# A graph layer with gated nodes: fourteen x blocks transposed in the head, node tasks one step further behind

### Which function is being tuned?

```python
em = jnp.concatenate([x[src], x[dst]], axis=-1)
em = jax.nn.relu(layer_norm(em @ msg_w + msg_b, msg_g, msg_beta))
em = em * edge_weights[:, None]
msgs = jax.ops.segment_sum(em, dst, num_segments=num_nodes)
...
messages = msgs / (counts + 1e-08) * valid
gate = jax.nn.sigmoid(x @ gate_w + gate_b)
combined = jnp.concatenate([x, messages], axis=-1)
h_new = jax.nn.relu(layer_norm(combined @ upd_w + upd_b, upd_g, upd_beta))
return gate * h_new + (1.0 - gate) * x
...
x = _layernorm(x + _L0_gnn_ref(x, edge_index, edge_weight, ...), axis=-1)
```

### What was edited?

Fourteen blocks (side 1 of pairs 20 to 33) get their x transposed and copied in the head, in six parts of 3, 2, 3, 1, 3 and 2 blocks, into fourteen tiles of their own; the loads go into tiles that the head does not use yet. Ten and six filler matmuls of TensorE in the head (`keep_busy`) are gone. In their steps these blocks skip `x_transposes` and `xT_of`; their x rows are still loaded for the residual. All node tasks get one more step of lag, the tasks of a step stand in another order on each engine, and the window buffers go from two pairs to three. The core of the diff:

```diff
+AHEAD = (3, 2, 3, 1, 3, 2)
+AHEAD_SIDE = 1
+AHEAD_FIRST = 20
+WINDOWS = 3
...
-        window = [sb(f"window{s}", [P, T * ROW]) for s in range(4)]
+        window = [sb(f"window{s}", [P, T * ROW]) for s in range(2 * WINDOWS)]
...
+        xT_ahead = [sb(f"xT_ahead{s}", [P, 512]) for s in range(n_ahead)]
+        x_ahead = [*y, *hT, *out_rows]
...
+        def is_ahead(k, b):
+            return b == AHEAD_SIDE and AHEAD_FIRST <= k.c < AHEAD_FIRST + n_ahead
+        def ahead_bank(n):
+            return ps_u[:, 512:1024] if n % 2 == 0 else ps_xd[:]
...
         def _(act):
+            def ahead_copies(part):
+                for n in ahead_range(part):
+                    act.wait_ge(ahead_in, n + 1)
+                    nc.scalar.copy(xT_ahead[n][:], ahead_bank(n)).then_inc(ahead_ready, 1)
             def xT_of(k, b):
-                act.wait_ge(x_in, k.at(2, b + 1))
+                if is_ahead(k, b):
+                    return
+                act.wait_ge(x_in, turned_here(k, b) + 1)
...
-            whole_edge(Step(1))
-            to_rstd(Step(2))
+            to_sides(Step(1))
+            ahead_copies(1)
+            to_deviation(Step(1))
+            ahead_copies(2)
+            emT_of(Step(1))
+            to_sides(Step(2))
+            ahead_copies(3)
+            to_deviation(Step(2))
+            ahead_copies(4)
...
         def _(pe):
+            def ahead_transposes(part):
+                for n in ahead_range(part):
+                    slot = n % len(x_ahead)
+                    pe.wait_ge(ahead_loaded[slot], n // len(x_ahead) * 16 + 16)
+                    wait(pe, ahead_ready, n - 1)
+                    for j in range(T):
+                        last = nc.tensor.transpose(tile(ahead_bank(n), j), tile(x_ahead[slot], j), ident)
+                    last.then_inc(ahead_in, 1)
...
-                node(back_transposes, at, 4, 0)
-                node(x_transposes, at, 3, 0)
+                node(x_transposes, at, 4, 0)
+                node(back_transposes, at, 5, 0)
                 edge(dst_transposes, at, 0)
+                edge(src_transposes, at, 0)
                 edge(message_update, at, 1)
-                edge(src_transposes, at, 0)
-                node(first_update, at, 3, 0)
-                node(update_transposes, at, 4, 1)
-                node(other_update, at, 3, 0)
+                node(first_update, at, 4, 0)
+                node(update_transposes, at, 5, 1)
+                node(other_update, at, 4, 0)
...
             message(Step(0))
-            keep_busy(10)
+            ahead_transposes(0)
             message_transposes(Step(0))
...
             message(Step(1))
-            keep_busy(6)
+            ahead_transposes(2)
             message_transposes(Step(1))
...
             rest_of_head()
-            walk(step, 5)
+            ahead_transposes(5)
+            ahead_copied(5)
+            walk(step, 6)
...
         def _(dve):
-                node(residual, at, 4, 1)
+                edge(rows, at, 1)
+                node(residual, at, 5, 0)
+                node(one_hots, at, 4, 1)
+                node(y_halves, at, 5, 0)
+                sums(at, 5, 0)
+                node(result, at, 6, 1)
+                node(residual, at, 5, 1)
                 edge(z_norm, at, 0)
-                node(y_halves, at, 4, 1)
-                node(result, at, 4, 0)
-                sums(at, 4, 1)
-                node(one_hots, at, 2, 0)
-                edge(rows, at, 0)
-                node(residual, at, 3, 0)
-                node(one_hots, at, 2, 1)
-                node(y_halves, at, 3, 0)
-                sums(at, 3, 0)
-                node(result, at, 4, 1)
+                node(y_halves, at, 5, 1)
+                node(result, at, 5, 0)
+                sums(at, 5, 1)
+                node(one_hots, at, 3, 0)
```

More of the change, by code:

```diff
@@ L162, in gnn_kernel, with ahead_range, turned_here @@
         ps_h = psum("ps_h")
+        def is_ahead(k, b):
+            return b == AHEAD_SIDE and AHEAD_FIRST <= k.c < AHEAD_FIRST + n_ahead
+        def ahead_range(part):
+            return range(sum(AHEAD[:part]), sum(AHEAD[:part + 1]))
+        def turned_here(k, b):
+            q = 2 * k.c + b
+            return q - sum(is_ahead(Step(r // 2), r % 2) for r in range(q))
+        def ahead_bank(n):
+            return ps_u[:, 512:1024] if n % 2 == 0 else ps_xd[:]
         def sel_out(n):
@@ L230, in gnn_kernel @@
         pads_stored = sem("pads_stored")
+        ahead_loaded = [sem(f"ahead_loaded{s}") for s in range(len(x_ahead))]
+        ahead_in, ahead_ready = sem("ahead_in"), sem("ahead_ready")
         met, weight_T, zeros_ready, sum_chain = sem("met"), sem("weight_T"), sem("zeros_ready"), sem("sum_chain")
@@ L249, in gnn_kernel @@
         x_loaded = [walk_sem(f"x_loaded{s}") for s in range(4)]
-        win_loaded = [walk_sem(f"win_loaded{s}") for s in range(4)]
+        win_loaded = [walk_sem(f"win_loaded{s}") for s in range(2 * WINDOWS)]
         out_stored = [walk_sem(f"out_stored{s}") for s in range(2)]
@@ L336, in spread, with load_ahead @@
             eng.dma_start(buffer[full:full + 1, 1, 0:over], row(v, (ET - 1) * P, over)).then_inc(semaphore, 16)
+        def load_ahead(eng, n):
+            slot, q = n % len(x_ahead), 2 * (AHEAD_FIRST + n) + AHEAD_SIDE
+            wait(eng, ahead_in, n - len(x_ahead) + 1)
+            eng.dma_start(tiles(x_ahead[slot][:]),
+                          x[q * BN:(q + 1) * BN, :].rearrange("(j p) h -> p j h", p=P)).then_inc(
+                              ahead_loaded[slot], 16)
         def first_indices(eng, v, side):
@@ L375, in _ @@
                 sp.dma_start(rows_dram[a:a + P, :], pad_rows[:]).then_inc(pads_stored, 16)
+            for n in range(4, min(11, n_ahead)):
+                load_ahead(sp, n)
             sp.wait_ge(pads_stored, 16 * len(pads))
@@ L393, in pair_ready @@
             def pair_ready(k, b=1):
-                wait(sp, u_done, k.at(4, 2 * b - 6))
+                wait(sp, u_done, k.at(4, 2 * b + 2 - 4 * WINDOWS))
                 if k.m is None:
@@ L403, in load_window @@
             def load_window(k, b, at):
-                slot = 2 * (k.c % 2) + b
+                slot = 2 * (k.c % WINDOWS) + b
                 for i in range(2):
@@ L459, in step @@
                     return
[L460 to L463, removed]
+                node(load_x, at, 3, 0)
+                node(windows, at, 3, 1)
+                node(load_x, at, 3, 1)
+                pair(window_starts, at, 1)
+                node(store_out, at, 6, 1)
+                node(store_out, at, 5, 0)
+                node(windows, at, 2, 0)
                 group_rows(at, 0)
-                node(load_x, at, 1, 0)
-                pair(window_starts, at, 0)
-                node(windows, at, 1, 0)
             def after_last_edge(at, windows):
                 if at.c > EG:
-                    node(load_x, at, 2, 0)
-                node(store_out, at, 5, 1)
+                    node(windows, at, 4, 1)
                 if at.c > EG:
-                    node(windows, at, 2, 0)
-                node(load_x, at, 2, 1)
-                node(store_out, at, 4, 0)
+                    node(store_out, at, 7, 1)
                 if at.c > EG:
-                    pair(window_starts, at, 1)
-                node(windows, at, 2, 1)
+                    node(windows, at, 3, 0)
+                if at.c > EG:
+                    pair(window_starts, at, 2)
+                if at.c > EG:
+                    node(load_x, at, 4, 1)
+                if at.c > EG:
+                    node(store_out, at, 6, 0)
+                node(load_x, at, 3, 0)
             def sum_by_node():
@@ L497, in sum_by_node @@
                 sp.wait_ge(sums_stored, 16 * (NB + 1))
-            for g in range(HEAD - 1):
-                store_rows(Step(g))
+            store_rows(Step(0))
+            for n in range(11, min(15, n_ahead)):
+                load_ahead(sp, n)
+            store_rows(Step(1))
+            for n in range(15, n_ahead):
+                load_ahead(sp, n)
             with is_general(sp):
@@ L511, in _ @@
                 store_rows(Step(1))
-                walk(lambda at: step(at, node_rows), 5)
+                walk(lambda at: step(at, node_rows), 7)
             with sp.Else():
-                walk(step, 5)
+                walk(step, 7)
             for s in range(2):
@@ L681, in to_rstd @@
                 z_rstd_of(g)
+            def to_rstd(g):
+                to_sides(g)
+                to_deviation(g)
             def whole_edge(g):
@@ L695, in step @@
                     return
[L696 to L700, removed]
-                edge(xsT_of, at, 0)
[L702 to L712, removed]
+                node(u_rstd_of, at, 5, 1)
+                node(xT_of, at, 4, 0)
+                node(first_norms, at, 5, 1)
+                node(y_ln_of, at, 6, 1)
+                node(other_norms, at, 5, 1)
+                edge(xdT_of, at, 0)
```

(172 more changed lines are left out.)

12 lines of the change are left out of this document (9 added, 3 removed).

### Where does the old version spend its time?

One profiled execution on the slowest core, in us unless ns is written; L12 is line 12 of the kernel. 1 busy time (PEld: TensorE's weight loads), 2 busy tenths in 40 slices (PEclk: granted clock), 3 DMA queues, 4 the chain that ended last, 5 costly groups with the idle time before them and its releaser, 6 DMA issues.

```text
span 581.6 us, 17153 instructions
## 1 busy us (share of the span) xinstructions
PE 540.9 (93%) x4589; PEld 521.7 (90%) x4636; DVE 527.7 (91%) x2406; ACT 529.5 (91%) x2504; POOL 374.1 (64%) x396
## 2 busy tenths in 40 slices
PE   3857999999999999999999999999999999999782
PEld 1756999999999999999999999999999999999771
DVE  5862699999999999999999999999999999999997
ACT  0334999999999999999999999999999999999893
POOL 6777777777777777777777777777777767200000
PEclk9997999999999999999999999999999999999996
DMA  5436688888877888888888888888887887765652
GB/s 123 104 91 171 163 225 209 232 217 221 233 208 207 234 214 220 231 209 232 215 221 229 211 218 225 220 219 231 207 236 211 222 228 204 192 177 157 178 156 73
DMA packets 194237, 115.92 MB, mean 199 GB/s; under 512 B 16141, under 2 KB 187606, under 8 KB 194134
## 3 DMA queue, kind: packets, MB, share of 16 engines
q1 hardware_dynamic: 179008, 87.95, 55.2%
q0 software_dynamic: 12544, 25.72, 18.8%
q10 hardware_dynamic: 2582, 1.08, 0.8%
HBM read 75.73 MB, written 38.97 MB: 197 GB/s over the span
## 4 chain that ended last, share of the span: by engine, by line
PE 59%; DVE 20%; ACT 11%; issue 5%; DMA 3%; SPq 1%; DVEq 0%; ACTq 0%
PE ps_u L874 10%; PE ps_u L876 9%; PE ps_z L837 6%; PE ps_z L839 5%; PE ps_e L820 5%; PE ps_z L852 5%; PE ps_x L860 5%; PE ps_h L898 5%; DVE y_stats L1208 5%; PE ps_t L891 4%; DVE out_rows L1253 4%; DVE y L1201 4%; ACT un L651 3%; ACT squares L592 3%; PE ps_e L846 3%
## 5 line engine op out<-in xcount | busy, mean ns | idle before, releaser
L522 POOL DMA_INDIRECT pair_rows<-in_x,gather_idx x384 | 366.2, 954 | 120.3 <-issue 114.4
L874 PE MATMUL ps_u<-u_x_gate,xT 128*128 128x129 f32 x760 | 151.0, 280 | 2.4 <-issue 1.3
L876 PE MATMUL ps_u<-window,onehot 128*128 128x128 f32 x760 | 146.7, 274 | 0.0
L874 PEld LDWEIGHTS ps_u<-u_x_gate,xT 128*128 128x128 f32 x760 | 115.1, 191 | 8.3 <-issue 3.0
L1253 DVE TENSOR_SCALAR out_rows<-y,y_small,y_rstd 128x128 f32<-128x128 f32 x392 | 108.6, 350 | 8.9 <-ACT y_rstd L674 6.4
L876 PEld LDWEIGHTS ps_u<-window,onehot 128*128 128x128 f32 x760 | 115.6, 192 | 0.0
L1201 DVE SCALAR_TENSOR_TENSOR y<-ps_h,gate_small,x_rows 128x128 f32<-128x128 f32 x392 | 110.0, 343 | 5.9 <-PE ps_h L898 1.8
L651 ACT ACTIVATE un<-ps_u,u_rstd 128x128 f32<-128x128 f32 x380 | 113.5, 377 | 0.2
L618 ACT ACTIVATE squares<-ps_u 128x128 f32<-128x128 f32 x380 | 102.2, 279 | 2.2 <-PE ps_u L876 1.1
L1208 DVE BATCH_NORM_STATS2 y_stats<-y 128x6 f32<-128x128 f32 x392 | 84.6, 278 | 0.2
L837 PE MATMUL ps_z<-weights,xsT 128*128 128x128 f32 x392 | 75.7, 275 | 4.3 <-DVE msg_rows L1180 1.9
(11 more groups left out here) (141 smaller groups left out, 998.9 us busy)
## 6 DMA issues: line engine op xcount, KB each, us to landing
x_rows<-in_x SPq DMA_DIRECT2D x98, 256.0 KB, 4.2
out<-out_rows SPq DMA_DIRECT2D x98, 256.0 KB
window<-rows_scratch SPq DMA_DIRECT2D x196, 112.9 KB
rows_scratch<-msg_rows SPq DMA_DIRECT2D x49, 258.0 KB
pair_rows<-in_x,gather_idx POOLq DMA_INDIRECT x384
const_in<-in_constants ACTq DMA_DIRECT2D x1, 570.0 KB, 7.2
rows_scratch<-pad_rows SPq DMA_DIRECT2D x5, 64.5 KB
const_in<-in_constants SPq DMA_DIRECT2D x1, 320.0 KB, 5.0
```

Of the source, the lines that this page charges most:

```text
L522: return nc.gpsimd.indirect_dma_start(rows[:, j * P:(j + 1) * P], None, x, bass.IndirectOffsetOnAxis(ap=offsets, axis=0))
L874: nc.tensor.matmul(u_tile(k, b, j, ROW), tile(xT[b], j), u_x_gate[:], start=True, stop=False, skip_group_check=True)
L876: last = nc.tensor.matmul(u_tile(k, b, j, P), tile(onehot[b], j), window[slot][:, j * ROW:j * ROW + P], start=False, stop=True, skip_group ...
```

### What were the times without the change?

| | us |
|---|---|
| median of 3 runs | 582.76 (581.97 to 585.05) |
| the profiled execution's time | 583.42 |
| its span | 581.6 |
| TensorE busy in the span | 540.9 |
| ScalarE busy | 529.5 |
| VectorE busy | 527.7 |
| GpSimd busy | 374.1 |

### What did the forecast say?

Three engines at once, TensorE, ScalarE and VectorE, were taken to bound the steady stretch. The sum was 582.8 + 9.0 - 1.7 - 4.9 = 585.2, put at 584.5 us for a tail in better order; range 579 to 589 us.

### Did it help?

The kernel now needs 2.0% more time.

| | before | after |
|---|---|---|
| median, first measurement | 582.46 us (4 runs) | 593.64 us (4 runs) |
| ratio | | 1.0201 (95% interval 1.0158 to 1.0245) |
| ratio in a later measurement | 586.16 us (13 runs) | 593.14 us (4 runs): 1.0107 (1.0060 to 1.0153) |
| span of the profiled execution | 581.6 us | 591.8 us |

The change makes the kernel slower, by 11.2 us where it was first measured and by 7.0 us in the later measurement, where the kernel before was itself slower. Ratios are always to the kernel before in the same set of runs, and can differ from the quotient of the medians by up to 0.3%; stretches are compared between traces.

A forecast was written before the change was run, and what follows sets the result against it.

The forecast's parts named there:

- the head's work counted "as free, or as a microsecond or two at worst": In the head, the moved transposes and copies fall into TensorE and ScalarE gaps: free, or a microsecond or two at worst.
- The extra pair behind the last edge: In the tail, one more node pair is left, at VectorE's pace, and adds 8.97 us.
- 1.7 us back from the step with edges alone: In step 3, the node part of 10.93 us goes; the step takes 9 to 9.5 us, giving about 1.7 us back.
- 0.35 us a step from fourteen steps: In the steady stretch, fourteen steps without one block's transposes and copy save about 0.35 us each, 4.9 us in all.
- The third pair of row buffers removes no wait that I can see: In the window loads, the third buffer pair was expected to gain nothing, as TensorE has almost no waits.

### Why was the prediction wrong?

The prediction was 584.5 us, within 579 to 589; the kernel took 593.64 us against 582.46 before. The main cause of the loss is two costs of about the same size in the traces, 8.96 us in the head, from the blocks turned ahead, and 8.46 us in the tail, from the extra lag; the 7.17 us that the steps between them give back do not pay for both. The first cost was missed. Stretches are counted by the message rows, VectorE's last product on an edge group: the head ends with those of group 3, the tail begins with those of group 48, the last.

- **The step that failed: the head's work counted "as free, or as a microsecond or two at worst".** It cost 8.96 us up to the message rows of edge group 3 (71.94 against 62.98 us). With the fourteen blocks alone in the old kernel the same point came 8.80 us late and the tail was as before, so it is these blocks, not the lag. The prediction went by the engines' idle time in the head; but the head is one chain of waits, and the question is what stands at each place of it. With the first nine blocks alone the head lost 1.94 us, as estimated; by the difference of these two runs the last five cost 6.86 us more. Three of them stood between the message of group 2 and a branch on a flag; without them the branch passes beside ScalarE's squares and VectorE's norm, with them TensorE came to it late and stood idle for 5.11 us behind them (3.93 us in the changed kernel). The other two stood ahead of the first work of the walk's first step (step 3, that of edge group 3), 2.4 us with the copy that they wait for (55.98 to 58.37 us). Moving the three behind the branch did not help: that kernel took 594.33 us, and there they took 4.1 us of the chain themselves, 1.68 us of it idle. In the changed kernel itself more was lost early: group 1's rows were 3.80 us late, and 1.92 us in a repeat, where the fourteen alone showed 0.64 us.
- **The extra pair behind the last edge: right.** Forecast 8.97 us, measured 8.46; with the lag, the new orders and the third pair of buffers alone the tail was 47.3 us against 38.8, with VectorE busy 43.25 us in it against 35.25.
- **1.7 us back from the step with edges alone: not there in the time.** With nothing turned ahead that step lasted 9.95 us from its first work on TensorE to that of the next step, against 10.93 before and a forecast of 9 to 9.5. But group 3's rows came no earlier (63.14 against 62.98 us) and group 5's by 0.56 us. The granted clock was 0.50 (1.2 GHz) from 46 to 62 us in that run, where the kernel before was back at 1.00 from 56 to 62 us: with edges alone TensorE waits between its matmuls, and there it ran what was left at half clock. What goes with the clock is seen in two profiles of the changed kernel: the step lasted 7.24 us where the clock was 1.00 from 61 to 66 us, and 9.77 us where it was 0.50 from 59 to 65 us. "TensorE: Matmul & The Clock Gate" of the Trainium skill, section "Loop structure matters more than you think", shows a loop with a long DMA wait ahead of every matmul as one that runs cold. The waits here were for ScalarE and VectorE, of 0.68 and 2.43 us, and the granted clock was 0.50 with them as well. A step with gaps need not run so throughout: in the faster of those two profiles TensorE was busy 2.84 of 6 us from 62 to 68 us at a clock of 0.98, and the clock fell to 0.50 only behind the gap, from 68 to 70 us. Why the two profiles differ is open.
- **0.35 us a step from fourteen steps: nearly right.** A step went from 10.62 to 10.31 us, 4.3 us in all against 4.9. But with the fourteen blocks alone, in the old lag and orders, the middle took 479.27 us against 479.78: only 0.5 us came back, and the one-hot compare waited 6.3 us in all for window loads. So the gain needed the rest of the change.
- **"The third pair of row buffers removes no wait that I can see": right for this trace, but the sum lacks 2.7 us that the rest of the change gives back.** From 70 to 540 us the kernel before waits for no window, and 0.2 us for x loads. With the lag, orders and buffers changed together and nothing turned ahead, the middle took 477.06 us against 479.78. Of these 2.7 us, 0.7 come in the two steps behind group 3's rows, 0.9 between groups 10 and 18, where its waits for x loads fell, 0.3 in the last step, and the rest a little at a time. Which of the lag, the orders and the buffers does it was not told apart. The old orders could wait more: with nine blocks alone, the one-hot compare waited 6.3 us in all for window loads and TensorE 2.6 us for x loads, while the repeat of the change waited 0.4 us for x loads and for no window. That may be why the kernel before took 586 to 587 us later on while the change stayed at 593; it was not traced.

Taken singly, the fourteen blocks cost a ratio of 1.0111 and the lag with its orders and buffers 1.0036, while the whole change had 1.0107 in its repeat: in the total time the head's work weighs more, as 2.7 us of the lag's tail came back in the middle.

What stays open is why the branch holds TensorE for longer when it is reached late: for 3.93, 4.27 and 5.11 us in the three traces with three blocks ahead of it, and for 2.43 to 3.14 us in the four without, where the norm ran beside it. "Runtime: NRT & Kernel Launch" of the Trainium skill, section "Instruction fetch mechanics", says that a taken branch breaks the sequential prefetch of instructions, and that a target outside what is held at the time has to be fetched by DMA before execution goes on. The traces are in keeping with it. In all seven of them a packet of 16 KB on the DMA queue q8, marked "instruction", starts 2.5 to 2.9 us before TensorE goes on behind the branch: at 49.0 us, against 51.92, with the fourteen blocks alone, and at 51.9, against 54.51, in the changed kernel. With the three blocks moved behind the branch one more starts at 50.0 us, ahead of the stop of 1.68 us that ends at 52.39. That these packets are TensorE's instructions is not shown, nor why the packet came 2.2 us after TensorE's last transpose in one run (46.81 us) and at the end of its matmuls in another.

### What carries over to other kernels?

Idle time of an engine in a head or a tail isn't room: work put there is free only beside a link of the chain that another engine is busy with, so place each piece against the chain of waits, and keep pieces away from the front of a branch, which here was hidden only where it was reached early. One more step of lag in a software pipeline costs a whole extra unit of the lagging work in the tail, at the pace of the engine that bounds that work alone, and what the lighter first step should give back can be lost to a lower clock. Count both before moving work of 0.3 us a step, and see that what the step gains is not lost to a load that then comes late.

### What did the runs show of the hardware?

- At one and the same branch TensorE stood idle for 2.43 to 3.14 us in four traces, with a norm beside it, and for 3.93 to 5.11 us in the three with more transposes ahead of it. In one of the four it stopped once more, for 1.68 us, a few transposes later. Each time a 16 KB packet of a queue marked "instruction" had started 2.4 to 2.9 us before it went on.
- A lone step with gaps ran at a granted clock of 0.50 although TensorE was counted busy for 4.02 of 5 and 4.27 of 6 us of it; with node work beside it, busy 5.80 of 6 us, the clock was 1.00. But the clock does not follow from the gaps of the same stretch: in one profile of the changed kernel this step ran at 0.98 with TensorE busy 2.84 of 6 us and lasted 7.24 us, in another it was at 0.50 for most of the step, which lasted 9.77 us.
- The same kernel before took 582.46, 587.15 and 586.16 us (medians) on three occasions, while the change took 593.64 and 593.14: a difference of 0.5% between two schedules that is measured on one occasion need not hold on the next.
